# Second attention of a two-layer block: rotary score products on half the partitions, subtraction of the maximum and row sums moved into ScalarE's exponentials, new orders on all engines

**Profile.** How to read it: one execution, slowest core, us unless ns; L and a number is a source line. 1 busy time by engine, 2 the same in 40 slices (tenths; PEclk the granted TensorE clock), 3 DMA queues, 4 the chain that set the end, 5 groups by cost and what they waited for, 6 DMA issues and landing times.

```text
span 667.2 us, 12890 instructions
## 1 busy us (share of the span) xinstructions
PE 625.3 (94%) x4480; PEld 568.4 (85%) x4480; DVE 482.1 (72%) x1246; ACT 265.6 (40%) x778; POOL 228.2 (34%) x276
## 2 busy tenths in 40 slices
PE   7489999999979999999789999999999987999996
PEld 7378989867869999998579999999999976888885
DVE  3867777764644776665777777877887776888885
ACT  1146556556425555555412323233232322232322
POOL 0522121223542333330353454345444452221211
PEclk9689999998699999999689999999999998999999
DMA  7990000030021111121200000000000000000000
GB/s 234 348 243 2 1 1 2 1 125 18 0 95 41 49 49 49 49 46 42 90 1 1 1 1 1 1 1 1 1 2 1 1 1 0 18 24 26 17 25 25
DMA packets 24245, 27.30 MB, mean 41 GB/s; under 512 B 4851, under 2 KB 22325, under 8 KB 23925
## 3 DMA queue, kind: packets, MB, share of 16 engines
q1 hardware_dynamic: 20197, 19.26, 9.7%
q0 software_dynamic: 1872, 5.11, 2.8%
q10 hardware_dynamic: 2112, 2.10, 1.0%
HBM read 22.27 MB, written 4.19 MB: 40 GB/s over the span
## 4 chain that ended last, share of the span: by engine, by line
PE 82%; DVE 8%; issue 3%; DMA 3%; POOL 2%; ACT 0%; SPq 0%; POOLq 0%; ACTq 0%; DVEq 0%
PE ps L1844 12%; PE ps L1661 11%; PE ps L1770 10%; PE ps L1748 9%; PE ps L1483 5%; PE ps L1668 5%; PE ps L1757 4%; PE ps L1763 4%; PE ps L1524 2%; PE ps L1441 2%; PE ps L1616 2%; PE ps L1473 2%; PE ps L1738 2%; DMA x<-in_x 1%; PE ps L1649 1%
## 5 line engine op out<-in xcount | busy, mean ns | idle before, releaser
L1770 PE MATMUL ps<-krbd,rot 128*128 128x154 f32 x512 | 79.8, 300 | 0.0
L1661 PE MATMUL ps<-work,b 128*128 128x128 f32 x624 | 74.0, 279 | 0.0
L1770 PEld LDWEIGHTS ps<-krbd,rot 128*128 128x128 f32 x512 | 73.0, 195 | 0.2 <-DVE rot L1224 0.2
L1661 PEld LDWEIGHTS ps<-work,b 128*128 128x128 f32 x624 | 72.8, 195 | 0.2
L533 POOL DMA_INDIRECT lg_all<-xn_dram,tok_i x39 | 39.2, 1006 | 73.9 <-PE ps L1649 58.3
L747 ACT ACTIVATE work<-ps,bst 128x128 f32<-128x128 f32 x156 | 48.9, 364 | 26.1 <-PE ps L1661 26.1
L561 POOL TENSOR_TENSOR pc<-pc,pmax 128x616 f32<-128x616 f32 x32 | 38.9, 1217 | 57.4 <-DVE pmax L1236 57.4
L557 POOL TENSOR_TENSOR pc<-pc,psm 128x616 f32<-128x616 f32 x32 | 39.8, 1243 | 43.8 <-DVE psm L1244 43.7
L1748 PE MATMUL ps<-vw_hi,pcT_hi 128*128 128x256 f32 (+1 forms) x160 | 48.6, 304 | 0.0
L1748 PE MATMUL ps<-vw_lo,pcT_hi 128*128 128x256 f32 (+1 forms) x160 | 45.9, 287 | 0.0
L1748 PE MATMUL ps<-vw_hi,pcT_lo 128*128 128x256 f32 (+1 forms) x160 | 45.7, 285 | 0.0
(11 more groups left out here) (266 smaller groups left out, 1564.6 us busy)
## 6 DMA issues: line engine op xcount, KB each, us to landing
w<-in_L_ffn_w SPq DMA_DIRECT2D x6, 1024.0 KB
x<-in_x ACTq DMA_DIRECT2D x4, 512.0 KB, 10.3
xn_dram<-xng SPq DMA_DIRECT2D x16, 128.0 KB, 1.8
we<-in_L_ffn_We SPq DMA_DIRECT2D x2, 1024.0 KB, 6.6
out<-y SPq DMA_DIRECT2D x16, 128.0 KB, 1.7
trig<-in_c_trig SPq DMA_DIRECT2D x1, 1024.0 KB, 10.6
b<-in_L_xattn_w_out SPq DMA_DIRECT2D x1, 1024.0 KB, 11.6
b<-in_L_ffn_b SPq DMA_DIRECT2D x1, 1024.0 KB, 4.6
```

Source lines behind the costliest of these rows:

```text
L1661: last = nc.tensor.matmul(ps[:, 3 * l + s, P * m:P * m + P], stage[:, s, l, k, P * m:P * m + P], (hx, h1)[l][:, s, k, :], start=k == 0, st ...
L1770: last = nc.tensor.matmul(ps[:, g, 2 * LK * q:2 * LK * (q + 1)], rot[:, g, w, q, :], krbd[:, w, v].rearrange("p a k -> p (a k)"), start=Fa ...
```

**Timings so far.**

- median of 3 runs: 670.17 us (669.65 to 674.57)
- profiled execution, its own time: 668.98 us
- its span in the profile: 667.2 us
- mean granted TensorE clock: 0.951 of full speed
- TensorE busy: 625.3 us (94%)
- VectorE busy: 482.1 us (72%)
- ScalarE busy: 265.6 us (40%)
- GpSimd busy: 228.2 us (34%)
- second attention's steady period for a tile: 13.01 us

**Reference program.**

```python
kv_c = kv @ w_kv_comp                                  # 77 x 64
qc = q @ w_q_down                                      # 1024 x 96, q = layernorm(x)
q_nope = (qc @ w_q_up).reshape(b, lq, H, HD)           # H = 16, HD = 64
q_rope = (qc @ w_q_rope).reshape(b, lq, H, R)          # R = 64
q_rope = _rope(q_rope, jnp.arange(lq)[None, :, None])  # [x1*cos - x2*sin, x1*sin + x2*cos], halves of 32
k_nope = (kv_c @ w_k_up).reshape(b, lk, H, HD)
k_rope = _rope(kv_c @ w_k_rope, jnp.arange(lk)[None, :])
v = (kv_c @ w_v_up).reshape(b, lk, H, HD)
scores = (einsum('bhqd,bkhd->bhqk', q_nope, k_nope) + einsum('bhqr,bkr->bhqk', q_rope, k_rope)) * scale
scores = jnp.where(good[:, None, :, :], scores, neg)   # two or three keys for each query
attn = jax.nn.softmax(scores, axis=-1)
out = einsum('bhqk,bkhd->bqhd', attn, v).reshape(b, lq, H * HD)
return out @ w_out                                     # added to x
```

**Modification.** Only the second attention changes, with the loads of one of its weights.

- The rotary weights are loaded by 16 DMAs instead of one, so that a projection of 128 rows holds the first (or second) 32 features of four heads.
- VectorE still multiplies each projected group by cosines and sines, now into a buffer of its own; a new step (`join`) subtracts and adds the products, which gives the rotated halves. GpSimd joins groups 0 and 2, VectorE 1 and 3.
- The rotary scores are then, for each pair of heads, two products (first and second half features) of 64 partitions (two heads of 32 features on the block diagonal), instead of two of 128; neighbours in the order use partitions 0 to 63 and 64 to 127 and write to different banks.
- The maximum is stored negated. The subtraction on GpSimd and the sum on VectorE are gone: ScalarE takes the exponential head by head (8 instructions of 77 columns instead of one of 616), with the maximum as its bias and the sum as an accumulated output.
- TensorE's order has the rotary products in two pairs of groups, each behind the projections of both; the other engines' orders follow.
- One semaphore counts the 16 stores of an earlier layer in place of several.

```diff
@@ -411,7 +412,12 @@
             sp.dma_start(wkvc, io["L1_xattn_w_kv_comp"].rearrange("(k p) n -> p k n", p=P)).then_inc(c_w, 16)
             sp.dma_start(wqd[:], io["L1_xattn_w_q_down"].rearrange("(k p) n -> p k n", p=P)).then_inc(c_w, 16)
             half = RD // 2
-            sp.dma_start(wr[:].rearrange("c q r -> c (q r)"), io["L1_xattn_w_q_rope"]).then_inc(c_w, 16)
+            for k in range(16):
+                g, t, a, h = k // 8 * 2, k // 4 % 2, k // 2 % 2, k % 2
+                r0 = half * (2 * t + a)
+                h0 = RD * (4 * (g + t) + a) + half * h
+                sp.dma_start(wr[:, 2 * g + (h + a) % 2:2 * g + 4:2, r0:r0 + half],
+                             io["L1_xattn_w_q_rope"].rearrange("c (s r) -> c s r", r=2 * RD)[:, h0 // (2 * RD):h0 // (2 * RD) + 2, h0 % (2 * RD):h0 % (2 * RD) + half]).then_inc(c_w, 16)
             for a in range(2):
                 sp.dma_start(wkr[:, 0, RD * a:RD * a + RD], io["L1_xattn_w_k_rope"]).then_inc(c_w, 16)
                 sp.dma_start(wkr[:, 1, RD * a:RD * a + half], io["L1_xattn_w_k_rope"][:, half:RD]).then_inc(c_w, 16)
@@ -509,14 +515,13 @@
                     nc.gpsimd.tensor_tensor(krp[w][:, v], kruv[:, v if w == 0 else 1 - v], bcast(krt[:, v], 1, B), ALU.mult).then_inc(sC["kr_mul"], 1)
             pool.wait_ge(sC["kr_mul"], 5)
             for w, op in enumerate((ALU.add, ALU.subtract)):
-                for a in range(2):
-                    r = slice(RD * a, RD * a + RD)
-                    nc.gpsimd.tensor_tensor(krbd[r, w, :, a, :], krp[w][r, 0], krp[w][r, 1], op).then_inc(sC["kr_mul"], 1)
-                    pool.wait_ge(sC["kr_mul"], 6 + 2 * w + a)
+                for a in range(4):
+                    r = slice(RD // 2 * a, RD // 2 * (a + 1))
+                    nc.gpsimd.tensor_tensor(krbd[r, w, :, a % 2, :], krp[w][r, 0], krp[w][r, 1], op).then_inc(sC["kr_mul"], 1)
+            pool.wait_ge(sC["kr_mul"], 13)
...
@@ -556,24 +561,28 @@
                     wait(pool, sC["rsum_done"], 2 * m + c + 1)
                     nc.gpsimd.tensor_tensor(pc[:, c], pc[:, c], bcast(psm[:, c], 2, LK), ALU.mult).then_inc(sC["norm_done"], 1)
 
-                def sub(m, c):
-                    wait(pool, sC["max_done"], 2 * m + c + 1)
-                    nc.gpsimd.tensor_tensor(pc[:, c], pc[:, c], bcast(pmax[:, c], 2, LK), ALU.subtract).then_inc(sC["sub_done"], 1)
-
-                if live(i, u):
-                    norm(n, 1)
-                if live(i, u + 1):
-                    sub(n + 1, 0)
-                    norm(n + 1, 0)
-                    sub(n + 1, 1)
+                def join(g):
+                    wait(pool, sC["turned"], 4 * (n + 1) + g + 1)
+                    wait(pool, sC["s_ps"], 2 * n + 1 + g // 2)
+                    for b, op in enumerate((ALU.subtract, ALU.add)):
+                        last = nc.gpsimd.tensor_tensor(rot[:, g, b], turned[:, 0, 0, b], turned[:, 0, 1, 1 - b], op)
+                    last.then_inc(sC["rot_pool"], 1)
+
+                if live(i, u + 1):
+                    join(0)
+                    join(2)
                 if live(i, u + 2):
                     latents_lo(i, u + 2)
+                if live(i, u + 1):
+                    norm(n + 1, 0)
                 if isinstance(i, int) and n == NT - 1:
                     deviations(sD["aggr"], NT - 2, sD["rstd"], 0, (slice(0, 1), slice(1, TPB - 1)))
                 if live(i, u):
                     wait(pool, sD["we_hi"], n + 1)
                     cols = bass.ds(2 * WCOLS * i + WCOLS * u, WCOLS)
                     nc.gpsimd.tensor_tensor(we_lo[:, cols], we[:, cols], we_hi[:, cols], ALU.subtract).then_inc(sD["we_lo"], 1)
+                if live(i, u + 1):
+                    norm(n + 1, 1)
 
             pipeline(body)
             deviations(sD["aggr"], NT, sD["rstd"], 3, (slice(TPB - 1, TPB),))
@@ -801,16 +810,19 @@
                     nc.scalar.activation(pcT_hi[0:rows(4), c, 4, :], PTB[0:rows(4), 1], ACT.Copy).then_inc(sC["ptb_ev"], 1)
 
                 def exponentials(c):
-                    wait(act, sC["sub_done"], 2 * n + 3 + c)
-                    nc.scalar.activation(pc[:, c], pc[:, c], ACT.Exp).then_inc(sC["exp_done"], 1)
+                    wait(act, sC["max_done"], 2 * n + 3 + c)
+                    for h in range(HC):
+                        last = nc.scalar.activation(pc[:, c, h], pc[:, c, h], ACT.Exp, bias=pmax[:, c, h:h + 1], accum_out=psm[:, c, h:h + 1])
+                    last.then_inc(sC["exp_done"], 1)
 
                 if live(i, u):
                     weights(0)
                     weights(1)
+                if live(i, u + 2):
+                    evac_xT(i, u + 2)
                 if live(i, u + 1):
                     exponentials(0)
                 if live(i, u + 2):
-                    evac_xT(i, u + 2)
                     evac_qc(i, u + 2)
                 if live(i, u + 1):
                     exponentials(1)
@@ -1220,9 +1231,16 @@
                 def rotate(g):
                     b, j = tile_at(i, u + 1)
                     wait(dve, sC["rope_ps"], 4 * (n + 1) + g + 1)
+                    wait(dve, sC["rot_dve" if g % 2 else "rot_pool"], 2 * (n + 1) + g // 2)
+                    nc.vector.tensor_tensor(turned[:, g % 2], bcast(ROPE[g % 2].rearrange("p (h q) -> p h q", h=2), 1, 2),
+                                            bcast(trig[:, :, bass.ds(P * j, P)], 2, 2), ALU.mult).then_inc(sC["turned"], 1)
+
+                def join(g):
+                    wait(dve, sC["turned"], 4 * (n + 1) + g + 1)
                     wait(dve, sC["s_ps"], 2 * n + 1 + g // 2)
-                    nc.vector.tensor_tensor(rot[:, g], bcast(ROPE[g % 2].rearrange("p (h q) -> p h q", h=2), 1, 2),
-                                            bcast(trig[:, :, bass.ds(P * j, P)], 2, 2), ALU.mult).then_inc(sC["rot_ready"], 1)
+                    for b, op in enumerate((ALU.subtract, ALU.add)):
+                        last = nc.vector.tensor_tensor(rot[:, g, b], turned[:, 1, 0, b], turned[:, 1, 1, 1 - b], op)
+                    last.then_inc(sC["rot_dve"], 1)
 
                 def mask(c):
                     b, j = tile_at(i, u + 1)
@@ -1233,14 +1251,10 @@
                                             negm[:, bass.ds(TPB * b + j, 1), :].unsqueeze(1).broadcast_to([P, 2, 4, LK]),
                                             ALU.add).then_inc(sC["mask_done"], 1)
                     wait(dve, sC["mask_done"], m)
-                    nc.vector.tensor_reduce(pmax[:, c], pc[:, c], AX.X, ALU.max).then_inc(sC["max_done"], 1)
-
-                def total(m, c):
-                    k = 2 * m + c + 1
-                    wait(dve, sC["exp_done"], k)
-                    wait(dve, sC["norm_done"], k - 2)
-                    nc.vector.tensor_reduce(psm[:, c], pc[:, c], AX.X, ALU.add).then_inc(sC["sum_done"], 1)
-                    wait(dve, sC["sum_done"], k)
+                    nc.vector.tensor_reduce(pmax[:, c], pc[:, c], AX.X, ALU.max, negate=True).then_inc(sC["max_done"], 1)
+
+                def inverse(c):
+                    wait(dve, sC["exp_done"], 2 * (n + 1) + c + 1)
                     nc.vector.reciprocal(psm[:, c], psm[:, c]).then_inc(sC["rsum_done"], 1)
 
                 def weights_lo(c):
@@ -1257,14 +1271,13 @@
                     aggregate(0, NT - EARLY)
                 if live(i, u + 1):
                     rotate(0)
-                if live(i, u):
-                    total(n, 1)
                 if isinstance(i, int) and n == 0:
                     dve.wait_ge(sC["rstd"], 4)
                 if live(i, u + 2):
                     normalise3(i, u + 2)
                 if live(i, u + 1):
                     rotate(1)
+                    join(1)
                 if live(i, u):
                     weights_lo(0)
                 if isinstance(i, int) and n in (-1, 0):
@@ -1274,21 +1287,24 @@
                     last.then_inc(sC["vw_lo"], 1)
                 if live(i, u + 1):
                     rotate(2)
+                    rotate(3)
+                    join(3)
                     mask(0)
-                    rotate(3)
                 if live(i, u):
                     weights_lo(1)
                 if live(i, u + 1):
-                    total(n + 1, 0)
                     if live(i, u - 1):
                         wait(dve, sC["x_ready"], n)
                     mask(1)
+                    inverse(0)
                 if live(i, u - 1):
                     if not live(i, u + 1):
                         wait(dve, sC["x_ready"], n)
                     bb, j = tile_at(i, u - 1)
                     jb = bass.ds(j, 1)
                     nc.vector.bn_stats(st_all[:, bb, jb, :].squeeze(1), x[:, bb, jb, :].squeeze(1)).then_inc(sC["stats"], 1)
+                if live(i, u + 1):
+                    inverse(1)
                 if isinstance(i, int) and n == NT - 1:
                     dve.wait_ge(sD["rstd"], 2)
                     normalise4(0, 0)
@@ -1750,7 +1766,7 @@
```

(60 more changed lines are left out.)

**After the run.** New time over old: 1.0239, so slower.

The changed kernel takes 686.39 us (median of 4 runs, 682.71 to 691.09) against 669.91 us before, 1.0239 times as long (95% interval 1.0157 to 1.0321): slower by some 16 us, where 24 us less was forecast.

What follows compares the result with a forecast made beforehand. TensorE's work (10.9 us a tile) and VectorE's loop (11.0) were to bound the second attention, 11.4 to 11.5 us with handing over; 1.5 to 1.6 us saved times 16 tiles, about 24 us, gave 646 us, range 636 to 658.

Steps and rivals of the forecast that it cites:

- TensorE's work: Second attention: 64-partition rotary products run two side by side, 2.1 us a tile less, leaving 10.9 us of TensorE work.
- VectorE's loop: Second attention, VectorE's cycle per tile: 9.5 us busy plus about 1.5 us waiting, 11.0 us, as long as TensorE's.
- Eight exponentials "about 2 us": ScalarE, second attention: a batch of eight exponentials takes about 2 us, at 0.22 to 0.3 us each.
- The second batch: ScalarE's second eight exponentials, about 2 us, begin only after VectorE's last maximum; VectorE waits for them before adding to x.
- The waiting: VectorE, before adding to x and the next tile's rotation: waits about 1.5 us a tile for the second batch.
- The busy time: VectorE per tile: loses two sums of 0.79 us, gains four joins of at most 0.28 us each; about 9.5 us.
- The rival in the prediction: Second attention's rotary products: halves not side by side, new waits on top, 13.5 us a tile, 678 us; slower 0.04.

**Why the prediction was wrong.**

**TensorE's work: right mechanism, a bit short.** The forecast was that rotary products of 64 partitions run two side by side, 2.1 us a tile less, so that TensorE's work falls from 13.0 to 10.9 us. With one exponential a half in place of eight (subtraction and sum left out), TensorE again ran without a gap, at 11.65 us a tile. The rotary products took 2.5 us instead of 4.2, so they save 1.7 and not 2.1; and the first group behind them took longer than the same group elsewhere (three transposes 0.48 against 0.33 us, the four latent matmuls 0.61 against 0.44 before), 0.3 us a tile in sum. The Trainium skill, TensorEngine Tiling (Array Packing), Key Properties, says that changing the tiling mode drains TensorE; the longer first groups fit that, but no run here shows the drain itself.

**VectorE's loop: the step that failed.** VectorE has to add a tile to x, rotate and mask the next tile and take its maxima, then wait for ScalarE's exponentials before it can add to x again. The prediction made this loop 9.5 us busy plus about 1.5 us of waiting, 11.0 us. It measured 10.6 us busy and 3.2 us idle, 13.8 us. Its terms:

- *Eight exponentials "about 2 us".* They took 2.75 us: 0.344 us from one head to the next, since each is an instruction of 0.35 us and a read of the accumulator of 0.19 us, overlapping in part. The forecast of 0.22 to 0.3 us each came from instructions with neither a bias nor a sum. By the Trainium skill, ScalarE: Activation LUTs, What ACT_TABLE_LOAD costs, an ACTIVATE whose bias is a pointer takes about 280 ns + 0.833 ns a column; for 77 columns that gives an estimate of 0.344 us, and the trace agrees (0.35 us).
- *The second batch starts "after VectorE's last maximum".* It was not that maximum which held it, but ScalarE, still busy with the first batch and then with the copy of the query latents out of PSUM. The loop ran over the first half's maximum and then 5.9 us of ScalarE work, against 7.8 us of VectorE's: both batches, not one, lay in it.
- *The waiting.* VectorE was idle 2.57 us ahead of the second reciprocal and 0.53 us ahead of the first, not about 1.5.
- *The busy time.* VectorE's normalisation was taken at its old length of 0.36 us. GpSimd's multiplication of the second half now starts just ahead of it, and it took 1.39 us. The Trainium skill, SBUF — State Buffer, Who interferes with whom, has VectorE and GpSimd share a pair of ports, so that a tensor_scalar in a two-port mode and a GpSimd instruction block each other; the trace agrees in length (1.39 us beside a multiplication of 1.21 us, 0.40 us away from it).

**The main cause of the slower time** is the wait of VectorE for the second half's eight exponentials, placed ahead of the addition to x and of the next tile's rotation. With that one reciprocal (and GpSimd's multiplication behind it) moved behind the next tile's first two rotations, and the same exponentials, the kernel took 660.25 us instead of 686.39, faster than the 671.07 us of the kernel before measured beside it. That also freed the normalisation (0.41 us). With the wait cut to 0.4 us by a single exponential a half (subtraction and sum left out) it took 649.72 us, again with the short normalisation. And the new softmax alone, on the old rotary products, took 682.79 us against 671.07. The held normalisation does not explain the loss by itself: moved away from GpSimd's work it fell by 1.0 us a tile, the period by 0.33 us, and the kernel took 683.07 us, 1.0208 times the kernel before against 1.0239 for the change, with intervals that overlap. What it adds beside the wait, once the wait is gone, was not tried.

**The rival in the prediction was the wrong one.** It had the half-partition products not running side by side. They did; the loss came from the loop that the prediction had named, and thought level with TensorE.

**What stays open.** 2.5 us of the longer span lie ahead of the second attention; the clock was granted a little less, 0.939 against 0.951. Inside the second attention it was 0.91 from 360 to 380 us, where the kernel before had 1.00, and 0.77 and 0.80 from 452 to 460 us, after TensorE had been busy 3.0 of the 4 us before. How much of the 17.9 us that is was not tried. The two tiles of 13.8 us were at a clock of 1.00, so the longer loop itself needs no lower clock. The sixteen weight loads do not account for the 2.5 us: the first rotary projection started at 331.4 us in the kernel before, at 333.9 in the changed one, and at 331.5 and 331.2 in two kernels that have the same sixteen loads (the one with the reciprocal moved and the one with the old softmax). What the rotary products give with the old softmax (subtraction on GpSimd, sums on VectorE) stays open too: put together in one order, it took 695.07 us, with VectorE busy 12.2 of 14.5 us.

**What to carry to other kernels.**

When a change moves work to an engine with idle time, follow that engine's own queue, not its busy share: ScalarE was busy 8.1 of 13.8 us and still set the period, since 5.9 us of it lay in one piece between VectorE's maximum and VectorE's next rotation. Before such a wait is placed in an in-order stream, look at what stands behind it; a small instruction that needs a late result (here a reciprocal of 0.20 us) belongs at the place where the result is ready, even if that is in the next step of the pipeline. Price instructions from rows of the same form: a bias from a tile and an accumulated sum made 77 columns cost 0.344 us where the forecast said 0.22 to 0.3.

**What the runs showed of the hardware.**

- The sum of an activation costs an instruction of its own, 0.19 us. In the changed kernel that read starts 0.25 us behind its activation, and the next activation 0.10 us behind the read, so activations of 77 columns with a bias and a sum follow each other at 0.344 us. No run has them without the sum.
- 16 matmul instructions of 64 partitions and 154 columns, alternating halves, took 1.25 us with one exponential a half: 78 ns each, against 131 ns for 128 partitions (eight in 1.05 us, in the kernel before).
- Two joins of 128 columns with both inputs in SBUF took 0.49 us on VectorE, 0.67 to 0.79 us beside GpSimd's work, and, in the kernel with the old softmax, one of them 1.30 us where GpSimd was multiplying 616 columns.
